# Attention keys multiplied in another order: one batch ahead, second pair first, copied out before the exponential

**Profile.** How to read it: one execution, slowest core, us unless ns; L and a number is a source line. 1 busy time by engine, 2 the same in 40 slices (tenths; PEclk the granted TensorE clock), 3 DMA queues, 4 the chain that set the end, 5 groups by cost and what they waited for, 6 DMA issues and landing times.

```text
span 3756.0 us, 42823 instructions
## 1 busy us (share of the span) xinstructions
PE 3514.9 (94%) x16460; PEld 1831.4 (49%) x16461; DVE 1645.7 (44%) x1958; ACT 858.7 (23%) x1254; POOL 793.9 (21%) x745
## 2 busy tenths in 40 slices
PE   7799989989999969999999979999999999999999
PEld 4455455455445533333333345556555555554554
DVE  7664545446446461111111135526436155662561
ACT  1231032023013221111111124325144152220110
POOL 5600400220140002222222220000000002582670
PEclk9899999999999989999999989999999999999999
DMA  6621122122112267888888974525345243240320
GB/s 188 217 80 44 63 86 68 52 65 86 50 42 66 85 261 263 312 310 309 287 328 275 373 230 131 151 93 161 98 145 155 76 142 95 101 151 17 135 101 36
DMA packets 93027, 556.61 MB, mean 148 GB/s; under 512 B 11288, under 2 KB 11424, under 8 KB 74976
## 3 DMA queue, kind: packets, MB, share of 16 engines
q1 hardware_dynamic: 58288, 445.28, 33.4%
q0 software_dynamic: 31392, 93.76, 9.4%
q10 hardware_dynamic: 3216, 15.68, 1.2%
HBM read 517.62 MB, written 40.71 MB: 149 GB/s over the span
## 4 chain that ended last, share of the span: by engine, by line
PE 57%; issue 22%; DMA 7%; DVE 6%; POOL 4%; ACT 3%; SPq 1%; POOLq 0%; DVEq 0%; ACTq 0%
PE PS L1825 10%; PE PS L2144 9%; PE PS L911 7%; PE PS L1061 6%; PE PS L868 6%; DMA bias<-in_b 5%; PE PS L1849 5%; PE PS L2158 4%; POOL qrope L1398 4%; PE PS L848 2%; PE PS L894 2%; DVE Sb L1306 1%; PE PS L998 1%; ACT Sb L1160 1%; DMA kvT_d<-cT 1%
## 5 line engine op out<-in xcount | busy, mean ns | idle before, releaser
L911 PE MATMUL PS<-Sb,kvN 121*128 121x400 f32 (+1 forms) x1536 | 537.7, 500 | 0.0
L1825 PE MATMUL PS<-W,hT 128*64 128x512 f32 x2208 | 510.8, 605 | 17.1 <-DMA bias<-in_b 14.1
L868 PE MATMUL PS<-kvT,wkr 128*128 128x363 f32 x1024 | 358.0, 496 | 34.6 <-ACT Sb L1176 26.3
L911 PEld LDWEIGHTS PS<-Sb,kvN 121*128 121x128 f32 (+1 forms) x1536 | 285.2, 190 | 204.7 <-DVE rz L1322 3.6
L1398 POOL TENSOR_TENSOR qrope<-qrope,rt 128x400 f32<-128x400 f32 x192 | 209.3, 1112 | 793.8 <-DVE rt L1275 793.6
L2144 PE MATMUL PS<-xh,wq 128*128 128x400 f16 x2048 | 349.1, 334 | 0.9 <-DVE xh L1237 0.9
L1061 PE MATMUL PS<-wb,ctxl 128*128 128x512 f32 x768 | 331.7, 593 | 4.2 <-ACT ctxl L1088 4.2
L2100 POOL TENSOR_SCALAR gtq<-stg,thr 128x1024 f16<-128x1024 f32 x96 | 291.7, 3053 | 180.9 <-DMA stg<-in_F 131.9
L1918 DVE TENSOR_TENSOR gu<-PS,bias 128x512 f32<-128x512 f32 x69 | 47.7, 692 | 643.3 <-PE PS L1825 634.2
L1825 PEld LDWEIGHTS PS<-W,hT 128*64 128x64 f32 x2208 | 154.5, 139 | 312.1 <-issue 291.7
L868 PEld LDWEIGHTS PS<-kvT,wkr 128*128 128x128 f32 x1024 | 197.3, 201 | 170.4 <-issue 81.9
(11 more groups left out here) (284 smaller groups left out, 3866.4 us busy)
## 6 DMA issues: line engine op xcount, KB each, us to landing
W<-in_W SPq DMA_DIRECT2D x96, 2048.0 KB, 9.6
stg<-in_F SPq DMA_DIRECT2D x32, 1536.0 KB, 6.2
kvT<-kvT_d SPq DMA_DIRECT2D x64, 726.0 KB, 4.2
kvN<-kvN_d SPq DMA_DIRECT2D x64, 726.0 KB
absin<-in_F POOLq DMA_DIRECT2D x48, 512.0 KB, 4.7
hn<-in_F POOLq DMA_DIRECT2D x48, 512.0 KB, 4.9
wb<-in_WB SPq DMA_DIRECT2D x8, 2560.0 KB, 9.1
wc_h<-in_WC SPq DMA_DIRECT2D x32, 576.0 KB, 5.7
```

What stands on the lines that cost most here:

```text
L868: mm = nc.tensor.matmul(PS[:, 2 * u + n, 0:LH], wkr[:, dc, u, w:w + P], kvT[b % 2][:, dc, n * LH:(n + 1) * LH], start=dc == 0, stop=dc == ...
L911: mm = nc.tensor.matmul(PS[:, value_bank(b) + dc, 0:GW], kvN[b % 2][0:k, lc, dc * P:(dc + 1) * P], Sb[b % 2][0:k, lc, :], start=lc == 0, s ...
L1825: mm = nc.tensor.matmul(PS[g * BS:(g + 1) * BS, 2 + u % 2, :], hT2[k][:, c, half * BS:(half + 1) * BS], W2[:, q, o:o + N1], start=c == 0, ...
```

**Starting point.**

| what | value |
| --- | --- |
| time, median of 3 runs | 3754.77 us |
| profiled execution, its own time | 3757.65 us |
| its span | 3756.0 us |
| PE busy | 3514.9 us, 94% |
| DVE busy | 1645.7 us, 44% |
| ACT busy | 858.7 us, 23% |
| granted TensorE clock, mean | 0.972 |
| key products (L868), busy | 358.0 us, 1024 instructions |
| scores (L894), busy | 209.1 us, 3072 instructions |
| values (L911), busy | 537.7 us, 1536 instructions |

**Computes.**

```python
# x: (8, 100, 1024), kv_c = ctx_512: (8, 722, 256); 16 heads, K = 128, D_CQ = 768, R = 64
q_hk  = (layernorm(x) @ Wq.T).reshape(b, s, H, K)
q_big = rope(einsum('bshk,hkq->bshq', q_hk, w_kc_q))     # layer 1 has no rotation here
kv_r  = rope(kv_c)
q_r   = einsum('bshq,hqr->bhsr', q_big, W_qr)
k_r   = einsum('bld,hdr->bhlr', kv_r, W_kr)              # the key products
scores = einsum('bhsr,bhlr->bhsl', q_r, k_r)
attn  = softmax(scores, axis=-1)
ctx_c = einsum('bhsl,bld->bhsd', attn, kv_r)             # the value products
ctx_lat = einsum('bhsd,hkd->bshk', ctx_c, w_kc_kv)
x = x + ctx_lat.reshape(b, s, H * K) @ Wo.T
```

**Change tried.** The tiles `qhk` and `qrope` move to where `qc` lies, and `rt` into the last score buffer, so that the key buffers are free during the `q_big` steps. Three key products (layer 0) or two (layer 1) stand before the first scores, and two follow in every step until all 16 are made; in layer 0 the first of them goes inside the last `q_big` steps of all groups but the first. In a step the second pair of heads of batch `st + 1` comes first, behind the scores, and the other key product later; both are copied out in front of Exp. The column sum goes to bank 5, the bank of the spreading (bank 4 for the first and last batch), behind the early key product, and the spreading waits for the reciprocal. VectorE sums the columns of batch 0 behind the negated maxima of batch 1.

```diff
-        pl0, pl1 = pshare.here(), pshare.here()
-
-        qhk = [pl0.put(f"qhk{i}", [P, T]) for i in range(2)]
-        qrope = [pl0.put(f"qrope{i}", [P, 2, HALF]) for i in range(NR)]
-        rt = [pl0.put(f"rt{i}", [P, 2, HALF]) for i in range(2)]
+        prt = Plan(nc, pa_sb.at - 4 * LC * GW, limit=pa_sb.at)
+        rt = [prt.put(f"rt{i}", [P, 2, HALF]) for i in range(2)]
+        pl1 = pshare.here()
...
-        pa.at = max(pa_sb.at, pl0.at, pl1.at)
+        pa.at = max(pa_sb.at, pl1.at)
         qc_at = pa.at
+        pl0 = pa.here()
+        qhk = [pl0.put(f"qhk{i}", [P, T]) for i in range(2)]
+        qrope = [pl0.put(f"qrope{i}", [P, 2, HALF]) for i in range(NR)]
         qc = pa.put("qc", [P, CC, B, GW])
+        assert pl0.at <= pa.at
...
-                next_kt(5)
-                next_kn(2)
-                next_kt(6)
-                next_kn(3)
-                next_kt(7)
-                next_kn(4)
+                for b in range(2, 5):
+                    next_kn(b)
+                    next_kt(b + 3)
+                next_kn(5)
...
-            return 4 if b == B - 1 else 7
+            return 4 if b in (0, B - 1) else 5
+
+        def key_bank(ly, b, u):
+            if ly == 0 and b < 2 and (b, u) != (1, 1):
+                return 4 * b
+            return 2 * u
 
         def lift_bank(n, more):
             return (3, 5)[n % 2] if more or n >= HA else n % 2
...
 
             return 2 * turned_of(a, half, ly) + a // 2
 
-        KEYS = [((2, 0), (2, 1)), ((3, 0), (3, 1)), ((4, 0), (4, 1)), ((5, 0), (5, 1)), ((6, 0), (6, 1)),
-                ((7, 0), None), ((7, 1), None), (None, None)]
-        KEYS_DONE = [3 + 2 * st for st in range(B - 1)] + [2 * B]
+        KEYS = ([(b, u) for b in range(B) for u in range(2)],
+                [(0, 0), (0, 1)] + [(b, 1 - n) for b in range(1, B) for n in range(2)])
+        AHEAD = (3, 2)
+
+        def keys_of(ly, st):
+
+            two = KEYS[ly][AHEAD[ly] + 2 * st:AHEAD[ly] + 2 * st + 2]
+            return two + [None] * (2 - len(two))
+
+        def keys_before(ly, st):
+
+            return min(AHEAD[ly] + 2 * st, 2 * B)
...
             def keys(hg, b, u, st=None):
 
-                if u == 0:
-                    pe.wait_ge(sem(f"{p}_kt{b % 2}"), 16 * (4 * hg + b // 2 + 1))
-                if st is None:
-                    if b == 0 and u == 0:
-                        pe.wait_ge(sem(f"{p}_wr"), 16 * (hg + 1))
-                        if ly == 0:
-                            pe.wait_ge(sem(f"{p}_rt"), NQ * (hg + 1))
-                    elif b == 1:
-                        pe.wait_ge(sem(f"{p}_kre"), 2 * B * hg + u + 1)
-                else:
+                pe.wait_ge(sem(f"{p}_kt{b % 2}"), 16 * (4 * hg + b // 2 + 1))
+                if st is not None:
                     pe.wait_ge(sem(f"{p}_se"), n_ev * hg + SEN * st + (2 if u else SEN))
+                elif b == 0 and u == 0:
+                    pe.wait_ge(sem(f"{p}_wr"), 16 * (hg + 1))
+                elif b == 0 and ly == 0:
+                    pe.wait_ge(sem(f"{p}_kre"), 2 * B * hg + 1)
+                elif ly == 0:
+                    pe.wait_ge(sem(f"{p}_rt"), NQ * hg + NQ - 1)
+                bank = key_bank(ly, b, u)
                 w = b // BH * R if ly == 0 else 0
                 for dc in range(CC):
                     for n in range(2):
-                        mm = nc.tensor.matmul(PS[:, 2 * u + n, 0:LH], wkr[:, dc, u, w:w + P], kvT[b % 2][:, dc, n * LH:(n + 1) * LH],
+                        mm = nc.tensor.matmul(PS[:, bank + n, 0:LH], wkr[:, dc, u, w:w + P], kvT[b % 2][:, dc, n * LH:(n + 1) * LH],
                                               start=dc == 0, stop=dc == CC - 1)
                 mm.then_inc(sem(f"{p}_kr"), 1)
...
                 for lc in range(LC):
                     bank = 2 * (lc // 2 % 2)
                     if lc == 0:
-                        if b == 0:
-                            if ly == 0:
-                                pe.wait_ge(sem(f"{p}_qre"), HA * (hg + 1))
-                            else:
-                                pe.wait_ge(sem(f"{p}_q1e"), 4 * (hg - g0) + 4)
-                        pe.wait_ge(sem(f"{p}_kre"), 2 * B * hg + KEYS_DONE[b])
+                        if b == 0 and ly == 0:
+                            pe.wait_ge(sem(f"{p}_qre"), HA * (hg + 1))
+                        elif b % BH == 0 and ly == 1:
+                            pe.wait_ge(sem(f"{p}_q1e"), 4 * (hg - g0) + 3 + b // BH)
+                        pe.wait_ge(sem(f"{p}_kre"), 2 * B * hg + keys_before(ly, b))
                         if b == B - 1:
                             pe.wait_ge(sem(f"{p}_se"), n_ev * hg + SEN * b)
-                    elif lc == 2:
-                        if b < B - 2:
-                            pe.wait_ge(sem(f"{p}_kre"), 2 * B * hg + KEYS_DONE[b] + 1)
                     elif lc == 4:
...
-                elif b != B - 2:
-                    pe.wait_ge(sem(f"{p}_rz"), B * hg + (b if b == B - 1 else b + 1))
...
             def softmax_sum(hg, b):
                 pe.wait_ge(sem(f"{p}_sum"), B * hg + b + 1)
-                if b == B - 1:
-                    pe.wait_ge(sem(f"{p}_nm"), B * hg + B)
-                elif b >= 1:
-                    pe.wait_ge(sem(f"{p}_cxe"), B * hg + b)
+                if z_bank(b) == 4:
+                    pe.wait_ge(sem(f"{p}_nm"), B * hg + (2 if b == 0 else B))
+                else:
+                    pe.wait_ge(sem(f"{p}_sb"), B * hg + b + 1)
                 nc.tensor.matmul(PS[:, z_bank(b), 0:GW], ones[0:LP, :], sums2[0:LP, 0, :], start=True, stop=True).then_inc(sem(f"{p}_z"), 1)
...
+                            if not first and k == NQ - 5:
+                                keys(hg, 0, 0)
                     if first:
                         prep_tensor(pe, NQ - 2)
                         prep_tensor(pe, NQ - 1)
                         pe.wait_ge(sem("c_ev"), NQ)
                         q_r_burst(hg, NBST - 1)
-                        for u in range(2):
-                            keys(hg, 0, u)
-                    else:
-                        for u in range(2):
-                            keys(hg, 0, u)
+                        keys(hg, 0, 0)
+                    keys(hg, 0, 1)
+                    keys(hg, 1, 0)
+                    if not first:
                         q_r_burst(hg, NBST - 1)
-                    for u in range(2):
-                        keys(hg, 1, u)
...
                         q_r1(hg, 1, half)
-                    for u in range(2):
-                        keys(hg, 1, u)
...
                 def spread(b):
                     pe.wait_ge(sem(f"{p}_nm"), B * hg + b + 1)
+                    if b >= 2:
+                        pe.wait_ge(sem(f"{p}_rz"), B * hg + b)
...
-                scores(hg, 0)
-                keys(hg, 2, 0, 0)
-                largest(0)
-                keys(hg, 2, 1, 0)
-                spread(0)
-                for st in range(1, B - 1):
-                    early, late = KEYS[st]
+                for st in range(B - 1):
+                    early, late = keys_of(ly, st)
                     scores(hg, st)
+                    keys(hg, *early, st)
                     if st >= 2:
                         softmax_sum(hg, st - 1)
-                    keys(hg, *early, st)
                     largest(st)
-                    values(hg, st - 1, 0)
+                    if st >= 1:
+                        values(hg, st - 1, 0)
                     if st == 1:
                         softmax_sum(hg, 0)
-                    spread(st)
+                    if st >= 1:
+                        spread(st)
                     if late:
                         keys(hg, *late, st)
-                    values(hg, st - 1, 1)
+                    if st == 0:
+                        spread(st)
+                    else:
+                        values(hg, st - 1, 1)
 
                 scores(hg, B - 1)
-                softmax_sum(hg, B - 2)
...
+                softmax_sum(hg, B - 2)
                 largest(B - 1)
...
             def c_key(hg, b, u):
-                copy(KR[b % 2][:, u, :].rearrange("p (n l) -> p n l", n=2), PS[:, 2 * u:2 * u + 2, 0:LH], "kr", 2 * B * hg + 2 * b + u + 1, "kre")
+                bank = key_bank(ly, b, u)
+                copy(KR[b % 2][:, u, :].rearrange("p (n l) -> p n l", n=2), PS[:, bank:bank + 2, 0:LH], "kr",
+                     2 * B * hg + KEYS[ly].index((b, u)) + 1, "kre")
...
-                    early, late = KEYS[st]
+                    early, late = keys_of(ly, st)
                     if early:
                         c_key(hg, *early)
...
-                    exponential(st)
                     if late:
                         c_key(hg, *late)
+                    exponential(st)
...
                     maxima(st)
                     negated(st)
+                    if st >= 2:
+                        inverse(st - 1)
+                    elif st == 1:
```

(28 more changed lines are left out.)

**Estimate beforehand.** The prediction took TensorE to bound the attention stages, with only its idle pieces able to fall. Its terms, 28 + 14 + 15 + 6 + 2 - 3 = 62 us saved, gave 3693 us, range 3664 to 3728 us.

**Effect.** New time over old: 0.9754, so faster.

The changed kernel took 3663.43 us (median of 4 runs, 3661.35 to 3665.2) against 3755.85 us before in the same comparison, a ratio of 0.9754 with a 95% interval of 0.9737 to 0.977. That is 92 us faster. The direction was forecast; the size was not: 62 us were forecast, and 3663.43 us lies just under the range that began at 3664 us.

The account below looks back on a forecast made before the run.

Parts of the forecast that it names:

- The bound and the direction: Attention stages: TensorE is the bound, idle only in short pieces; faster by over 0.2% at chance 0.92.
- The sum of the idle pieces: Four TensorE waits in attention, 94 us ceiling; with filled gaps and new costs, 62 us counted as saved.
- The second step of each group: Scores wait 4.62 us for a key copy behind Exp, keys 1.18 more; 3.5 us saved per group, 28 us.
- The waits of the key products on a score eviction outside that step: Other key waits, 17 us; second pair first needs only banks emptied earlier, so 14 us saved.
- The wait of the first keys on the rotation: First keys behind the rotation, a 7.8 us wait: 6 us saved.
- The column sum's wait on the scaled result: Column sum no longer needs the scaled result, the value product still does, later: 15 of 22.8 us saved.
- New waits: New costs: reciprocal about nothing, Exp shifted inside slack, QR's copy bare before the first scores; some 3 us in all.
- what can fall is those pieces: Attention stages: matrix products stay as many as before; only TensorE's short idle pieces can fall, 94 us at most.
- The way to slower: Reciprocal bare before 48 spreadings: 127 us added against at most 94 gained, ending at 3788 us; slower, chance 0.04.

**Why the gain came out half as large again as forecast.**

The change gave 92 us where 62 us were forecast. The main cause of the gain is that TensorE, which bounds the attention stages, idles less: 59 us of its idle time went (241.1 to 181.9 us of the span). What the forecast missed is that TensorE's busy time fell too, by 36 us. An estimated 25 us of that is TensorE running at its full clock for longer, because short idle pieces had been taking the clock down.

1. **The bound and the direction: right.** The forecast said that TensorE bounds the attention stages (8 groups of heads, each in 8 steps, one per batch) and that what can fall is its idle pieces. Afterwards a middle step shows no idle time in front of any product and lasts 17.73 us, where it was 18.29 us.

2. **The sum of the idle pieces: near in total, 62 us against 59 us, but by luck: its parts were wrong both ways.** The second step of each group, where the scores wait for a key copy behind Exp, was put at 28 us. It lost only about 12: before, 37.0 us behind the key copy and 8 times 1.18 us behind the last score copy, 46 us; after, 30.6 us behind the first score copy and 8 times 0.46 us, 34 us. Two score pairs had moved in front of the wait, but ScalarE copies them only behind Exp, so the wait merely changed its name. The waits of the key products on a score eviction outside that step, 17 us, went wholly, where 14 were counted. The wait of the first keys on the rotation was put at 6 us; with those keys taken out of the loop of the rotated products again the kernel was 11 us slower (3674.2 us), since one product covers four small waits. The column sum's wait on the scaled result, 23 us, went whole and not by 15, and 9 us of small waits of the scores on their own copies went uncounted. New waits, on the query's copy and on score copies at the end of a group, are about 10 us and not 3.

3. **The column sum: the step was mis-argued.** 15 of the 22.8 us of its wait were credited to it, whatever else was changed. Alone it gave nothing (3755.8 against 3755.6 us): the key product in front of it then waited 56.6 us for its bank instead of 26.3. With the second pair of heads first as well, whose bank is emptied earlier, that wait fell to 9.4 us and the kernel took 3716.3 us, 38 us less than the kernel before. On top of the whole key order the column sum was worth 12 us (3675.2 us without it). So its worth depends on the key order: it takes the column sum away from a gap that it had filled, and the key order closes that gap. What the pair order gives without the column sum was not timed.

4. **The step that failed: "what can fall is those pieces".** The forecast took TensorE's busy time as fixed, since the products stay the same, and so put this term at nothing. It fell by 36.0 us. The profile before showed it: in the second step of a group, a key product behind waits of 4.62 and 1.18 us took 4.54 us, while the same product elsewhere took 2.6 us. The traces divide the 36 us. TensorE was busy at the lower clock for 147.8 us before and 97.3 us after; in a key product one matrix instruction follows another after 0.61 us at that level and after 0.31 us at full clock, so about half of such time is lost, 74 and 49 us, and the clock's part is 25 us, an estimate. The other 11 us went at full clock: a middle step has TensorE busy for 17.64 us where it was 17.89 us, and if each of the 40 steps with a column sum behind the scores (five in each of 8 groups) saves as much, that makes 10 us, an estimate too. Idle 59, clock 25 and these 11 us are the 95 us by which the profiled span fell.

   That idle pieces cause the low clock is shown, not inferred: products that nobody reads, run in the wait of the second step, made the changed kernel 18.6 us faster (3644.9 us) and the old one 32 us faster (3722.7 us), with the granted clock up to 0.985 and 0.982. The page "TensorE: Matmul & The Clock Gate" of the Trainium skill, section "What's actually happening", says that the throttled state is the default and activity releases it. By that rule, this trace agrees: after the change the key product that follows the idle piece takes 4.24 us, the next one 2.63 us.

5. **The way to slower did not come.** The spreading of the negated maxima now waits for the reciprocal of the column sum; 48 times bare, that was feared to cost up to 127 us. It stayed in the shadow of the value product: the waits of TensorE after the change show none on it.

What stays open: the 25 us count every stretch at the lower clock, also in stages that the change does not touch; in the attention stages alone the same estimate gives 23 us. The other 11 us are no clock, but which products they belong to was not tested; the column sum's products became shorter, 60.6 to 53.8 us, as they no longer start behind a wait.

**What to carry to other kernels.**

When TensorE bounds a stage, price an idle piece at its length and at what the products behind it take too long; read the duration of the same product before and after the piece, and the granted clock. Find what ends the wait before filling it: here key products in the gap gave 0 and 6 us, the 6 within the noise, while moving two score copies in front of Exp, on the path itself, gave 22 us, and one key product more in what was left about another 9. Taking one wait away can uncover the next: the column sum's part was worth 0 us alone and 12 us on top of the key order, so an edit that gives nothing alone should be tried again together with the edit that closes the gap it opens.

**What the hardware showed that I had not expected.**

A kernel with 80 more matrix instructions is 18.6 us faster than without them, and PE's busy time rises while the time falls: 3492.4 us against 3478.9 us. The other way round, the column sum's part alone took PE's busy time from 3514.9 to 3503.0 us and left the time as it was. So the busy time of TensorE can't rank two kernels. The page "Trainium Kernel Development and Optimization" of the Trainium skill, section "Performance Expectations", calls matmul busy time a bad metric for how close a kernel is to roofline, for another reason, the pipelining of the products. By that warning, these runs agree in effect: a busy microsecond at the low clock holds about half the work, as the key products' matrix instructions follow each other after 0.61 us there and after 0.31 us at full clock.

The same idle piece can be followed by either clock. In the kernel with both key products in the gap, TensorE idled 2.72 us before the maxima in two groups; behind it the values took 6.66 us in one and 4.20 us in the other. The length of one piece alone does not settle whether the clock falls.
